# Attention values in two scaled fp16 parts in place of three bf16 parts, and three products per sum of heads in place of five

**Trace summary.** The page is one execution under the profiler, slowest core; times in us unless marked ns, Lnnn a source line. Parts: engine busy times, 40 slices in busy tenths (PEclk is TensorE's granted clock), DMA queues, the critical chain, the costliest instruction groups (busy, mean ns, idle before and its releaser), DMA issues.

```text
span 1389.3 us, 40113 instructions
## 1 busy us (share of the span) xinstructions
PE 1271.3 (92%) x15608; PEld 1214.1 (87%) x15608; DVE 1066.7 (77%) x2318; ACT 823.5 (59%) x1808; POOL 892.5 (64%) x1038
## 2 busy tenths in 40 slices
PE   6697876589999999999999999999999999999996
PEld 5697876489999999999999999999999999999986
DVE  4265853388888888888888888888888888888873
ACT  2343433176666666666666666666666666666661
POOL 0132322077777777777777777777777777777774
PEclk9899999599999999999999999999999999999997
DMA  5589999434444544444444444444444444444431
GB/s 157 77 171 200 170 196 167 92 85 106 108 109 107 115 104 108 110 109 108 109 111 111 111 112 108 112 111 108 107 107 107 107 107 107 107 107 108 96 74 39
DMA packets 361276, 158.53 MB, mean 114 GB/s; under 512 B 298432, under 2 KB 350656, under 8 KB 359808
## 3 DMA queue, kind: packets, MB, share of 16 engines
q1 hardware_dynamic: 361088, 155.97, 50.8%
HBM read 91.85 MB, written 43.05 MB: 97 GB/s over the span
## 4 chain that ended last, share of the span: by engine, by line
PE 44%; DVE 28%; issue 6%; ACT 2%; POOL 1%; DVEq 0%; DMA 0%; POOLq 0%; SPq 0%; ACTq 0%
PE ps_o L912 13%; PE ps_b L838 9%; DVE stats L1092 8%; DVE values L1135 7%; PE ps_a L838 5%; PE ps_m L857 4%; PE ps_s L881 4%; DVE y L1125 3%; PE ps_s L887 3%; DVE aT_lo L1112 3%; PE ps_a L930 3%; DVE ip_masked L1089 2%; DVE aT L1114 2%; ACT aT L1014 2%; PE ps_b L931 1%
## 5 line engine op out<-in xcount | busy, mean ns | idle before, releaser
L1192 POOL TENSOR_TENSOR prob_lo<-prob,prob_hi 128x512 f16<-128x512 f32 (+1 forms) x448 | 507.7, 1139 | 212.0 <-ACT prob_hi L1029 211.8
L1028 ACT ACTIVATE prob<-ps_s 128x512 f32<-128x512 f32 (+1 forms) x448 | 254.4, 568 | 313.9 <-PE ps_s L887 313.8
L912 PE MATMUL ps_o<-values,prob_hi 128*128 128x64 bf16 (+7 forms) x4992 | 293.0, 195 | 3.3 <-DVE heads L1106 1.5
L912 PE MATMUL ps_o<-values,prob_lo 128*128 128x68 bf16 (+7 forms) x3328 | 284.5, 195 | 0.0
L912 PEld LDWEIGHTS ps_o<-values,prob_hi 128*128 128x128 f16 x4992 | 257.4, 98 | 24.4 <-DVE heads L1106 2.1
L881 PE MATMUL ps_s<-q_hi_lo,keys 128*128 128x256 f32 x960 | 258.7, 303 | 0.0
L1029 ACT ACTIVATE prob_hi<-ps_s 128x512 f16<-128x512 f32 (+1 forms) x448 | 251.1, 560 | 0.0
L887 PE MATMUL ps_s<-q_hi_extra,keys 128*128 128x256 f32 x960 | 241.0, 287 | 0.8 <-ACT q_hi_extra L1018 0.8
L1092 DVE TENSOR_REDUCE stats<-ps_m 128x8 f32<-128x552 f32 x320 | 230.6, 721 | 0.0
L912 PEld LDWEIGHTS ps_o<-values,prob_lo 128*128 128x128 f16 x3328 | 214.3, 98 | 0.0
L1201 POOL TENSOR_TENSOR attn<-heads 128x128 f32<-128x128 f32 (+1 forms) x256 | 167.3, 653 | 57.1 <-DVE heads L1106 57.1
(11 more groups left out here) (156 smaller groups left out, 3064.9 us busy)
## 6 DMA issues: line engine op xcount, KB each, us to landing
x_in<-in_x_dram SPq DMA_DIRECT2D x64, 320.0 KB, 2.9
q_hi_extra<-q_hi_lo SPq DMA_DIRECT2D x64, 320.0 KB, 3.3
x_keep<-in_x_dram SPq DMA_DIRECT2D x64, 320.0 KB, 4.2
out_dram<-y SPq DMA_DIRECT2D x128, 160.0 KB, 2.9
k_scratch<-k_stage SPq DMA_DIRECT2D x16, 770.0 KB, 5.8
keys<-k_scratch SPq DMA_DIRECT2D x256, 48.1 KB, 2.1
ctx_in<-in_ctx_dram SPq DMA_DIRECT2D x64, 128.0 KB, 3.1
v_scratch<-v_stage SPq DMA_DIRECT2D x64, 120.0 KB, 5.5
```

The costliest lines, as they stand in the source:

```text
L912: last = mm(o[:, :, oo:oo + w], stat, v[:, :, a:a + w], start=first, stop=False, skip_group_check=True)
L1028: nc.scalar.activation(prob[:, s, 0:w], ps_s[RING[s]][:, 0:w], ACT.Exp)
L1192: nc.gpsimd.tensor_tensor(prob_lo[par(b)][:, s, 0:w], prob[:, s, 0:w], prob_hi[par(b)][:, s, 0:w], ALU.subtract).then_inc(s_lo, 1)
```

**Old kernel.**

- time, median of 3 runs: 1388.37 us (1388.08 to 1392.24)
- profiled execution, its own time / its span: 1391.13 / 1389.3 us
- TensorE matmul busy: 1271.3 us (92%), 15608 matmuls
- TensorE weight load busy: 1214.1 us (87%)
- VectorE busy: 1066.7 us (77%)
- ScalarE busy: 823.5 us (59%)
- GpSimd busy: 892.5 us (64%)
- chain that ended last: TensorE 44%, VectorE 28%, issue 6%, ScalarE 2%, GpSimd 1%
- DMA: 361276 packets, 158.53 MB, 298432 packets under 512 B

**Computes.**

```python
q = _split_heads(hidden_states @ w_q, HEADS)
k = _split_heads(text @ w_k, HEADS)
v = _split_heads(text @ w_v, HEADS)
out_text = _merge_heads(_sdpa(q, k, v))
mask_ip = _ip_mask(bbox, B, S, hidden_states.dtype)
k_ip = _split_heads(ip_h @ w_k_ip, HEADS)
v_ip = _split_heads(ip_h @ w_v_ip, HEADS)
out_ip = _merge_heads(_sdpa(q, k_ip, v_ip, mask=mask_ip))
out = out_text + IP_SCALE * out_ip
return out @ w_out + b_out + residual
```

**Change tried.** Values are divided by a factor of their batch and kept as two fp16 parts. The factor is 2^-14 times the largest absolute weight times the sum of the absolute context elements of the batch, tails included: VectorE adds up absolute values of each loaded context tile, TensorE adds them over the rows of a batch with a matrix of ones, and VectorE forms the factor and its inverse. ScalarE writes the high part with the inverse as scale, VectorE the low part; the third part and its operations on ScalarE and GpSimd are gone. The tail values of the first stage stay on chip in fp32 and are split and stored in the second stage, those of the first 32 batches from its ninth step on, the others at its end. In the main stage the sum of heads has three products (high by high, high by low, low by high), the spread has two thirds of the elements, and the normalisation multiplies by the factor in the same operation.

```diff
-SLOT = 50
+SLOT = 34
...
+BOUND = 2.0 ** -14
+TINY = 1e-30
...
-    v_scratch = nc.dram_tensor("v_scratch", (NB, H, KEYS, 3 * DH), bf16, kind="Internal").ap()
+    v_scratch = nc.dram_tensor("v_scratch", (NB, H, KEYS, 2 * DH), fp16, kind="Internal").ap()
...
-        own_rows = sb("own_rows", [P, TILES, SLOTS * (SLOT - 2)], bf16)
+        own_rows = sb("own_rows", [P, TILES, SLOTS * (SLOT - 2)], fp16)
...
-        values = [sb(f"values{q}", [P, VCOLS], bf16) for q in range(2)]
+        values = [sb(f"values{q}", [P, VCOLS], fp16) for q in range(2)]
...
-        raw_v = [sb(f"raw_v{q}", [P, TILES, 3 * DH], bf16) for q in range(2)]
+        raw_v = [sb(f"raw_v{q}", [P, TILES, 2 * DH], fp16) for q in range(2)]
+        fac = sb("value_scale", [P, NB], fp32)
...
-                        for u, (n, g, count) in enumerate(TILES_IN):
-                            sp.wait_ge(s_vlo, u + 1)
-                            for o in range(count):
-                                sp.dma_start(v_scratch[:, :, ROW0[n] + 2 * g + o, :],
-                                             v_stage[u % 4][o * NB:(o + 1) * NB].rearrange("p h s c -> p h (s c)")
-                                             ).then_inc(s_vst[u % 4], 16)
...
+                            nc.scalar.copy(vt_keep[0:r, u, :], ps_v[u % 2][0:r, 0:D]).then_inc(s_vk, 1)
...
+                        for n in range(2):
+                            nc.vector.tensor_reduce(w_most[:, n:n + 1], raw_w[n][:].rearrange("p k n -> p (k n)"), AX.X, ALU.max,
+                                                    apply_absolute_value=True)
...
+                            nc.vector.tensor_reduce(part_sums[0:r, u:u + 1], tail_in[n][g][0:r, :], AX.X, ALU.add,
+                                                    apply_absolute_value=True).then_inc(s_sums, 1)
...
+                        def store_tail(h, u):
+                            n, g, count = TILES_IN[u]
+                            sp.wait_ge(s_tlo, tail_count(h, u))
+                            for o, r in enumerate(tail_rows(h, u)):
+                                sp.dma_start(v_scratch[h * NB // 2:(h + 1) * NB // 2, :, ROW0[n] + 2 * g + o, :],
+                                             vt_stage[r:r + NB // 2, u].rearrange("p h s c -> p h (s c)")).then_inc(s_tst, 16)
...
+                                    sp.wait_ge(s_sum, 2 * i + u + 1)
...
+                            if early_tail(i):
+                                store_tail(*early_tail(i))
+                        for u in range(len(TILES_IN)):
+                            store_tail(1, u)
...
+                        def batch_sums(i):
+                            pe.wait_ge(s_sum, 2 * i + 2)
+                            if i == 0:
+                                pe.wait_ge(s_tsc, 1)
+                            else:
+                                pe.wait_ge(s_c, 2 * i)
+                            for h in range(2):
+                                last = nc.tensor.matmul(ps_f[:, 4 * i + 2 * h:4 * i + 2 * h + 2], halves[h][:], sums[i % 2][:],
+                                                        start=True, stop=True)
+                            last.then_inc(s_bs, 1)
...
-                        def v_mid(pair):
-                            act.wait_ge(s_vrest, pair + 1)
-                            nc.scalar.copy(v_stage[pair % 4][:, :, 1, :], heads_of(v_rest[pair % 4][:])).then_inc(s_vmid, 1)
+                            act.wait_ge(s_c, 2 * (pair // 2) + 2)
+                            nc.scalar.activation(v_stage[pair % 4][:, :, 0, :], heads_of(ps_v[pair % 2][:, 0:D]), ACT.Copy,
+                                                 scale=unscale[:, pair // 2 % 2, pair % 2:pair % 2 + 1]).then_inc(s_vhi, 1)
+
+                        def tail_hi(h, u):
+                            act.wait_ge(s_ct, h + 1)
+                            for r in tail_rows(h, u):
+                                nc.scalar.activation(vt_stage[r:r + NB // 2, u, :, 0, :], heads_of(vt_keep[r:r + NB // 2, u, :]),
+                                                     ACT.Copy, scale=tail_unscale[r:r + NB // 2, h:h + 1]).then_inc(s_thi, 1)
...
-                        def v_left(pair):
+                        def v_lo(pair):
                             dve.wait_ge(s_vhi, pair + 1)
+                            nc.vector.scalar_tensor_tensor(
+                                out=v_stage[pair % 4][:, :, 1, :], in0=heads_of(ps_v[pair % 2][:, 0:D]),
+                                scalar=unscale[:, pair // 2 % 2, pair % 2:pair % 2 + 1], in1=v_stage[pair % 4][:, :, 0, :],
+                                op0=ALU.mult, op1=ALU.subtract).then_inc(s_vlo, 1)
+
+                        def tail_lo(h, u):
+                            for o, r in enumerate(tail_rows(h, u)):
+                                dve.wait_ge(s_thi, tail_count(h, u) - WIDTHS[u] + o + 1)
+                                nc.vector.scalar_tensor_tensor(
+                                    out=vt_stage[r:r + NB // 2, u, :, 1, :], in0=heads_of(vt_keep[r:r + NB // 2, u, :]),
+                                    scalar=tail_unscale[r:r + NB // 2, h:h + 1], in1=vt_stage[r:r + NB // 2, u, :, 0, :],
+                                    op0=ALU.mult, op1=ALU.subtract).then_inc(s_tlo, 1)
+
...
+                        def scales(i):
+                            dve.wait_ge(s_bs, i + 1)
+                            b = slice(4 * i, 4 * i + 4)
+                            then(nc.vector.scalar_tensor_tensor(
+                                out=fac[:, b].rearrange("p (u h) -> p u h", h=2), in0=ps_f[:, b].rearrange("p (h u) -> p u h", h=2),
+                                scalar=w_top[:, 1:2], in1=tail_scale[:, b].rearrange("p (u h) -> p u h", h=2),
+                                op0=ALU.mult, op1=ALU.add))
+                            for h in range(2):
+                                nc.vector.reciprocal(unscale[h * HT:(h + 1) * HT, i % 2, :],
+                                                     fac[h * HT:(h + 1) * HT, b].rearrange("p (u h) -> p u h", h=2)[:, :, h]).then_inc(s_c, 1)
+                            dve.wait_ge(s_c, 2 * i + 2)
+
+                        def sum_context(pair):
+                            dve.wait_ge(s_ctx[pair % 4], 32 * (pair // 4 + 1))
                             if pair >= 4:
-                                dve.wait_ge(s_vlo, pair - 3)
-                            nc.vector.tensor_tensor(heads_of(v_rest[pair % 4][:]), heads_of(ps_v[pair % 2][:, 0:D]),
-                                                    v_stage[pair % 4][:, :, 0, :], ALU.subtract).then_inc(s_vrest, 1)
+                                dve.wait_ge(s_bs, pair // 2 - 1)
+                            nc.vector.tensor_reduce(sums[pair // 2 % 2][:, pair % 2:pair % 2 + 1], ctx_in[pair % 4][:], AX.X, ALU.add,
+                                                    apply_absolute_value=True).then_inc(s_sum, 1)
...
+                        def tail_scale_rows(h):
+                            then(nc.vector.tensor_tensor(picked[:], fac[:], fold[:], ALU.mult))
+                            then(nc.vector.tensor_reduce(tail_unscale[:, h:h + 1], picked[:], AX.X, ALU.add))
+                            nc.vector.reciprocal(tail_unscale[:, h:h + 1], tail_unscale[:, h:h + 1]).then_inc(s_ct, 1)
+                            dve.wait_ge(s_ct, h + 1)
...
-                            pool.wait_ge(s_vmid, pair + 1)
-                            nc.gpsimd.tensor_tensor(v_stage[pair % 4][:, :, 2, :], heads_of(v_rest[pair % 4][:]),
-                                                    v_stage[pair % 4][:, :, 1, :], ALU.subtract).then_inc(s_vlo, 1)
...
-                                for pr, parts in ((prob_hi, 3), (prob_lo, 2)):
+                                for pr, parts in ((prob_hi, 2), (prob_lo, 1)):
...
-                            nc.vector.tensor_tensor(heads[u % 2][:, 0:ns, :], o[:, :, 1:17],
-                                                    inv[:, 0:ns].rearrange("p (n o) -> p n o", o=1).broadcast_to([P, ns, DH]),
-                                                    ALU.mult).then_inc(s_nm, 1)
+                            nc.vector.scalar_tensor_tensor(
+                                out=heads[u % 2][:, 0:ns, :], in0=o[:, :, 1:17], scalar=fac[:, c[1]:c[1] + 1],
+                                in1=inv[:, 0:ns].rearrange("p (n o) -> p n o", o=1).broadcast_to([P, ns, DH]),
+                                op0=ALU.mult, op1=ALU.mult).then_inc(s_nm, 1)
...
-                                .broadcast_to([P, GTILES[g], SLOTS, 3 * DH]),
+                                .broadcast_to([P, GTILES[g], SLOTS, 2 * DH]),
```

More of the change, by code:

```diff
@@ L168, in xattn_kernel @@
             s_ident = sem("ident_loaded")
+            vt_keep = sb("vt_keep", [P, (TT + 1) // 2 + NIP // 2, D], fp32, st_w)
+            halves = [sb(f"half_ones{n}", [P, P], fp32, st_w) for n in range(2)]
+            fold = sb("batch_of_row", [P, NB], fp32, st_w)
+            tail_sum = sb("tail_sum", [P, 1], fp32, st_w)
```

(101 more changed lines are left out.)

53 lines of the change are left out of this document (22 added, 31 removed).

**Effect.** The edit saved 3.4% of the run time.

The changed kernel took 1341.45 us (median of 4 runs, 1338.48 to 1347.07) against 1388.38 us before: ratio 0.9661, 95% interval 0.9624 to 0.9697. It is faster, but the forecast of 1306 us promised 82 us less and 47 came.

The account below looks back on a forecast made before the run. TensorE was taken to set the pace, with the chain running through VectorE for about half of each period. 1388 us less 88 in the main stage plus 6 in the stages ahead gave 1306 us, range 1270 to 1340.

Parts of the forecast that it names:

- Price of a product: Main stage, head sums: 31.5 ns per product; 52 of 130 per batch dropped removes 1.64 us.
- What of it counts: Main stage: of 1.64 us per batch from dropped products, about 1.15 us lies in the TensorE half; the rest gives nothing.
- a wait behind the query split: Main stage: shorter head sums cover less of the query split, so TensorE must wait; 0.35 us per batch taken off.
- The shorter spread: Main stage, VectorE half: two value spreads (0.77 and 0.96 us) shrink from 1200 to 800 elements, about 0.58 us less per batch.
- Scaling in the normalisation: Main stage, head normalisation: multiplying by the factor there was counted as free.
- The stages ahead: Before the main stage: about 8 us less without early tail-value stores, 12 to 16 us more later; net 6 us more.
- the tail stores: Key and value stage: stores return in twice as many transfers, half behind its last batches; 12 to 16 us more.
- the DMA share of 0.99: Key and value stage, last batches: DMA share already 0.99 where half of the returning tail-value transfers fall.
- The sum: Whole kernel: 1388 - 88 + 6 = 1306 us, the 88 being 1.38 us by 64 main-stage batches.
- The strongest way to slower: Main stage: more waits lower TensorE's granted clock to 0.89, 17.3 us a batch, 1404 us; chance of slower 0.03.

**Why the prediction was wrong, step by step.**

**The main cause of the result.** The gain is that of the dropped products; the rest of the change adds up to nothing in the main stage. The kernel before with three of its five products, its long spread and third value part kept, took 1341.0 us; the changed kernel took 1341.5; the kernel before took 1388.4 beside the changed one and 1389.7 beside the other. In the traces both have a period of 16.35 us per batch, against 17.15.

**Price of a product, right.** The prediction took 31.5 ns per head sum and 1.64 us per batch for 52 of them. In the traces a run of 25 took 0.82 us and a run of 15 takes 0.51, 31 ns for each one dropped.

**What of it counts, right in size, in part by luck.** The prediction let 1.15 us count, which is about 36 products: all dropped ones but those of sum 1 (a batch has four sums, 0 to 3). It took off 0.35, with no working for that size, for a wait behind the query split: 0.80 us per batch. The products alone measured 0.80 (17.15 to 16.35). But only the 26 products of the sums 2 and 3, 0.82 us, lie on the loop of waits from engine to engine that sets the period. Behind them TensorE makes the last scores; ScalarE takes their exponentials, copies the statistics, and then the third part of the queries; VectorE splits that, and the attention transposes wait for it: they begin 0.15 us after that split ends, in every batch before and after the change. The last exponentials began 0.77 us earlier (5.26 and 4.50 us after the start of the input split), and that is nearly the whole gain. Sum 0 lies beside this branch, and its 0.31 us gave nothing. With the products put back in the sums 0 and 1 the kernel took 1356.7 us, 15 more than the changed one, as sum 0 then outlasts the branch by 0.23 us; sum 1 is free. With them put back in the sums 2 and 3 it took 1378.8 us, 37 more. So a wait behind a query split is where a part was lost, and it was there before the change. TensorE also stands 0.46 us each before the third query projection (16.7 us in 36 waits), but the loop does not pass there.

**The shorter spread, wrong, and this is the step that failed.** A spread is VectorE's operation that lays the values of a batch over the columns of their heads; a batch has two long ones and a short one. The prediction read the chain of waits through VectorE for half the period, took that half as VectorE's, and counted 0.58 us per batch, 37 us, for spreads of two thirds of the elements. On top of the dropped products it was worth nothing. Two things were off:

- The size. The two long spreads fell by 0.34 us on the chain (0.77 to 0.57 and 0.96 to 0.82), not by 0.58. An undisturbed one fell from 0.78 to 0.57 us, by 0.21 where a third is 0.26. The second one starts while GpSimd is at work and, in both kernels, ends a fixed time after that operation (last section).
- The place. In that half, from VectorE's split of the attention to its split of the next input, VectorE already waited 0.27 us per batch for ScalarE's copy of the transposed input. The half took 6.04 us before the change and 6.01 after it, and VectorE's wait grew to 0.48. When three of the eight products for each half of the output projection, which is TensorE's work there, were left out of the changed kernel, it took 5.79. So it was TensorE's work as much as VectorE's. A chain of waits names one of several branches that end together; the others were within 0.3 us.

The spread is not worthless by itself. Shortened alone in the kernel before it saved 14 us (1375.5 against 1389.7), since there TensorE waited 0.34 us per batch for VectorE's maxima, and without that wait its work on the loop began 0.21 us earlier. With the products dropped too, the earlier start meets the next limit: TensorE begins the first query projection 0.06 us after VectorE's input split ends, in every batch, and the second one 2.24 us after the start of that split, with the short spread as with the long one. With the output projection cut to five products, the kernel with the short spread took 1326.1 us and the one with the long spread 1337.3, where they had been level. So the two savings did not add: 0.21 and 0.80 us alone, 0.80 together.

**Scaling in the normalisation, called free.** It cost VectorE 59 ns each (492 to 551), 0.24 us per batch. The third query projection starts 0.06 us later for it (5.14 us after the start of the input split in the four kernels with the scaling that were profiled, 5.08 in the three without it that have three products or the short spread), but the attention transposes do not (7.45 and 7.42), as the loop does not pass there. The changed kernel and the three-product kernel without the scaling are level at 16.35 us. The claim on the time stood within 0.03 us per batch; the claim on the operation did not. No kernel has three products and the short spread without the scaling, so these two are not separated any further.

**The stages ahead, forecast 6 us more, measured about 0.** The two profiles give 1.3 us less, but this changes from one kernel to the next: the first input of the main stage is asked for at 244.3 to 246.1 us in four kernels with the old stages, at 244.2 to 247.7 in four with the new ones. The first stage ended 10 us earlier (8 forecast). The key and value stage, which also makes the scales and stores one value part less, became 8.7 us longer, where 12 to 16 were put on the tail stores alone. Of this, 7.7 us lie behind its last store of values, where 13 of the 26 tail stores are issued; the other 13 lie beside the projections, and up to there the stage is 1.0 us longer. The prediction took the DMA share of 0.99 at 180 to 192 us for the end of the stage too; from 235 to 245 us, behind its last store, it was 0.88 before the change, and 0.66 beside the tail stores from 232 to 244 us after it.

**The sum.** In the main stage 88 us were forecast: 51 for the products, which came, and 37 for the spread, which did not.

**The clock.** The strongest way to slower was a falling clock of TensorE. The granted clock stayed at 1.00 in the steady stretch with the engine busy for 94% of it.

What stays open: the cut output projection gained 0.23 us where VectorE's idle time allowed 0.48. The reason is read from the chain and not tested: the input transposes wait behind the fourth product for the maxima, and an exchange of those two in TensorE's order was not tried.

**What to carry to other kernels.**

Where a pipeline with a fixed order keeps two engines as busy as here (TensorE for 97% of the time, VectorE for 85%), a saving counts only up to the slack of the next branch of the loop. Before a term of the sum is taken from the chain of waits, measure the same stretch between two fixed events on every engine, and take off the idle time of the engine that is to be relieved: here 0.27 us of it before the input split would have told that the stretch was not VectorE's alone. Look for pairs of events with the same distance in every batch, as the 0.15 us from the query split to the attention transposes: such a pair is a wait that binds, also where it is too short to stand out in a list of waits. And price two savings on one loop together, since each can end at the same next limit.

**What the runs showed of the hardware.**

The same spread of 480 elements takes VectorE 0.40 us or twice that, by what GpSimd does at the time. In the changed kernel it starts at 810.22 us, when no GpSimd operation is under way (the next one starts at 810.38), and the mean of this form is 400 ns. In the kernel before with the short spread it starts 0.06 us after a subtraction of GpSimd; VectorE first, then GpSimd:

```profile
811.31 0.88 DVE L1135 TENSOR_TENSOR values<-raw_v,own_rows 128x480 bf16<-128x480 bf16 x1
```

```profile
811.25 0.68 POOL L1192 TENSOR_TENSOR prob_lo<-prob,prob_hi 128x256 f16<-128x256 f32 x1 [1.83 <-ACT prob_hi L1029]
```

It ends at 812.19 us, 0.26 us after GpSimd's operation. The Trainium skill, page SBUF — State Buffer, sections "Who interferes with whom" and "SBUF: two separate sides", says that a VectorE operation with two SBUF inputs and a GpSimd operation that reads SBUF contend for a shared pair of ports, that the one that starts first holds it for its whole instruction, and that the other one waits. This case's traces agree with it. Of the two long spreads of a batch one always starts with no GpSimd operation under way and takes 0.57 us for 800 elements and 0.78 for 1200. The other always starts beside one and ends a fixed time after it, 0.43 us for 800 elements and 0.64 for 1200, the same within 0.01 us over the 35 to 38 batches between 600 and 1200 us in each kernel. That is the undisturbed time less 0.14 us, as for 480 elements, so a small part of the spread is done before it waits. Its own duration, 0.8 to 1.1 us, then tells where GpSimd was, and not its size. The element type makes no difference: 800 elements take 0.57 us undisturbed, and end 0.43 us after GpSimd, in fp16 as in bf16.
